# Causal layer of a four-layer graph network: pieces of 256 columns, two banks for h, b2 by a rank-one product, centred weights in the last step

## The edit

The two banks of h are now one for each half of 256 columns, and each h product is issued twice, on 256 columns. The second effects bank is copied out in two pieces. The first relu stays with ScalarE, the second goes to VectorE. b2 is put into the v banks by a product of a constant 1/64 matrix with b2 (high part in 64 rows, rest in 64 rows), and the split of v reads the v banks themselves, without the addition on VectorE. The product with w12 moves between the two effects products; in the first step the transposes of v and the product that gives w12 go there. In the last step the weights are w2 less their row means, and x + b2, centred, is prepared in the first step, so that the sums come out centred and the sum and centring of the norm go.

```diff
-        h_ps, vT_ps = [pb(f"h_ps{i}", [128, 512]) for i in range(2)], pb("vT_ps", [128, 512])
+        h_ps, vT_ps = [pb(f"h_ps{i}", [128, 256]) for i in range(2)], pb("vT_ps", [128, 512])
...
+            pool.memset(share_raw[:, :], 1.0 / 64).then_inc(b2_set, 1)
+            pool.wait_ge(b2_set, 1)
+            pool.tensor_copy(share[:, :], share_raw[:, :]).then_inc(b2_set, 1)
+            pool.tensor_copy(b2_hl[:, :], k.b2_b[:, :]).then_inc(b2_set, 1)
+            pool.wait_ge(b2_set, 3)
+            pool.tensor_tensor(b2_hl[64:128, :], k.b2_b[64:128, :], b2_hl[64:128, :].bitcast(F32), ALU.subtract).then_inc(b2_set, 1)
...
         @block.tensor
         def _(pe):
+            def effects(step, c):
+
+                wait(pe, e_done, 3 * step - 2 + c + (c == 1))
+                for n in range(NT):
+                    i, t = n // 2, 4 * (n % 2) + n // 2
+                    if c == 0 and n % 4 == 0:
+                        pe.wait_ge(v_lo, 2 * step + n // 4 + 1)
+                    last = pe.matmul(e_ps[c][:, :], v_hl[:, i, n % 2, :, :].rearrange("p a f -> p (a f)"), k.adjT[:, t, HALVES[c]],
+                                     start=(n == 0), stop=(n == NT - 1))
+                last.then_inc(e_f, 1)
+
             pe.transpose(w2T_ps, k.w2[:, :], k.ident[:, :])
             pe.matmul(bias_ps, k.w1v[:, :], k.b2[:, :], start=True, stop=True).then_inc(w2T_f, 1)
             keep_busy(pe, e_ps[0][:, :], k.ones, 3)
-            pe.wait_ge(given_set, 1)
-            for i in range(4):
-                last = pe.transpose(vT_ps[:, tile(i)], v[:, i, :, :].rearrange("p c f -> p (c f)"), k.ident[:, :])
-            last.then_inc(vT_f, 1)
             for step in range(STEPS):
-
-                for c, ch in enumerate(HALVES):
-                    wait(pe, e_done, 2 * step - 1 + c)
-                    for n in range(NT):
-                        i, t = n // 2, 4 * (n % 2) + n // 2
-                        if c == 0 and n % 4 == 0:
-                            pe.wait_ge(v_lo, 2 * step + n // 4 + 1)
-                        last = pe.matmul(e_ps[c][:, :], v_hl[:, i, n % 2, :, :].rearrange("p a f -> p (a f)"), k.adjT[:, t, ch],
-                                         start=(n == 0), stop=(n == NT - 1))
-                    last.then_inc(e_f, 1)
-
+                effects(step, 0)
+                if step == 0:
+                    for i in range(4):
+                        last = pe.transpose(vT_ps[:, tile(i)], v[:, i, :, :].rearrange("p c f -> p (c f)"), k.ident[:, :])
+                    last.then_inc(vT_f, 1)
+                    pe.wait_ge(bias_done, 1)
+                    pe.matmul(w12_ps, w2T[:, :], k.w1v[:, :], start=True, stop=True).then_inc(w12_f, 1)
+                else:
+
+                    pe.wait_ge(w12_done, 1)
+                    for n, cols in enumerate(COLS):
+                        last = pe.matmul(h_ps[n][:, :], w12[:, :], h[:, cols], start=True, stop=False)
+                    last.then_inc(h_used, 1)
+                effects(step, 1)
                 if step == 0:
                     pe.wait_ge(vT_done, 1)
-                    pe.matmul(h_ps[0][:, :], k.w1v[:, :], vT[:, :], start=True, stop=False)
-                for c, ch in enumerate(HALVES):
-                    pe.wait_ge(e_done, 2 * step + c + 1)
-                    last = pe.matmul(h_ps[step % 2][:, :], k.w1e[:, c, :], eff[:, ch], start=False, stop=(c == 1))
-                last.then_inc(h_f, 1)
-                if step == 0:
-                    pe.wait_ge(w2T_done, 1)
-                    pe.matmul(w12_ps, w2T[:, :], k.w1v[:, :], start=True, stop=True).then_inc(w12_f, 1)
+                    for n, cols in enumerate(COLS):
+                        pe.matmul(h_ps[n][:, :], k.w1v[:, :], vT[:, cols], start=True, stop=False)
+                pe.wait_ge(e_done, 3 * step + 1)
+                for n, cols in enumerate(COLS):
+                    pe.matmul(h_ps[n][:, :], k.w1e[:, 0, :], eff[:, cols], start=False, stop=False)
                 for n in range(2):
-                    pe.wait_ge(h_done, 2 * step + n + 1)
-                    wait(pe, v_done, 2 * step - 1 + n)
+                    pe.wait_ge(e_done, 3 * step + 2 + n)
+                    pe.matmul(h_ps[n][:, :], k.w1e[:, 1, :], eff[:, 512 + 256 * n:768 + 256 * n], start=False, stop=True).then_inc(h_f, 1)
+                if step < LAST:
+                    pe.wait_ge(b2_set, 4)
+                    for n in range(2):
+                        pe.matmul(v_ps[n][:, :, :, :].rearrange("p i c f -> p (i c) f"), share[:, :],
+                                  b2_hl[:, :].unsqueeze(1).broadcast_to([128, 4, F]), start=True, stop=False, skip_group_check=True)
+                else:
+                    pe.wait_ge(base_set, 6)
+                weights = w2_centred if step == LAST else k.w2
+                for n, relu in enumerate((h_done, h_late)):
+                    pe.wait_ge(relu, step + 1)
                     for i in range(2):
-                        last = pe.matmul(v_ps[n][:, i, :, :].rearrange("p c f -> p (c f)"), h[:, tile(2 * n + i)], k.w2[:, :],
-                                         start=True, stop=True)
+                        last = pe.matmul(v_ps[n][:, i, :, :].rearrange("p c f -> p (c f)"), h[:, tile(2 * n + i)], weights[:, :],
+                                         start=(step == LAST), stop=True, skip_group_check=True)
                     last.then_inc(v_f, 1)
-                if step == 0:
-                    pe.wait_ge(w12_done, 1)
-                if step < STEPS - 1:
-                    pe.matmul(h_ps[(step + 1) % 2][:, :], w12[:, :], h[:, :], start=True, stop=False).then_inc(h_used, 1)
 
         @block.scalar
         def _(act):
@@ -1607,28 +1631,27 @@
                     if step == 0:
                         act.wait_ge(given_set, 1)
                     else:
-                        act.wait_ge(v_done, 2 * step - 1 + n)
-                    act.activation(part(v_hl[:, :, :, 0, :], n), part(v, n), ACT.Copy).then_inc(v_hi, 1)
+                        act.wait_ge(v_f, 2 * step - 1 + n)
+                    act.activation(part(v_hl[:, :, :, 0, :], n), part(v, n) if step == 0 else v_ps[n][:, :, :, :],
+                                   ACT.Copy).then_inc(v_hi, 1)
                 if step == 0:
+                    act.wait_ge(w2T_f, 1)
+                    act.activation(w2T[:, :], w2T_ps, ACT.Copy)
+                    act.activation(b1_next[:, :], bias_ps, ACT.Identity, bias=k.b1[:, 0:1]).then_inc(bias_done, 1)
                     act.wait_ge(vT_f, 1)
                     act.activation(vT[:, :], vT_ps[:, :], ACT.Copy).then_inc(vT_done, 1)
-                    act.wait_ge(w2T_f, 1)
-                    act.activation(w2T[:, :], w2T_ps, ACT.Copy).then_inc(w2T_done, 1)
-                    act.activation(b1_next[:, :], bias_ps, ACT.Identity, bias=k.b1[:, 0:1]).then_inc(bias_done, 1)
-                for c, ch in enumerate(HALVES):
-                    act.wait_ge(e_f, 2 * step + c + 1)
-                    act.activation(eff[:, ch], e_ps[c][:, :], ACT.Copy).then_inc(e_done, 1)
-                act.wait_ge(h_f, step + 1)
-                for n in range(2):
-                    cols = slice(256 * n, 256 * n + 256)
-                    if step == 1 and n == 0:
-                        act.wait_ge(bias_done, 1)
-                    bias = k.b1 if step == 0 else b1_next
-                    wait(act, h_used, step)
-                    act.activation(h[:, cols], h_ps[step % 2][:, cols], ACT.Relu, bias=bias[:, 0:1]).then_inc(h_done, 1)
-                if step == 0:
                     act.wait_ge(w12_f, 1)
                     act.activation(w12[:, :], w12_ps, ACT.Copy).then_inc(w12_done, 1)
+                act.wait_ge(e_f, 2 * step + 1)
+                act.activation(eff[:, HALVES[0]], e_ps[0][:, :], ACT.Copy).then_inc(e_done, 1)
+                act.wait_ge(e_f, 2 * step + 2)
+                for cols in COLS:
+                    act.activation(eff[:, 512 + cols.start:512 + cols.stop], e_ps[1][:, cols], ACT.Copy).then_inc(e_done, 1)
+                if step == 1:
+                    act.wait_ge(bias_done, 1)
+                wait(act, h_used, step)
+                act.wait_ge(h_f, 2 * step + 1)
+                act.activation(h[:, COLS[0]], h_ps[0][:, :], ACT.Relu, bias=(b1_next if step else k.b1)[:, 0:1]).then_inc(h_done, 1)
             for q in range(2):
                 norm.squares(act, q)
 
@@ -1643,16 +1666,40 @@
                 for n in range(2):
                     dve.wait_ge(v_hi, 2 * step + n + 1)
                     dve.wait_ge(given_set, 1)
-                    dve.tensor_tensor(part(v_hl[:, :, :, 1, :], n), part(v, n), part(v_hl[:, :, :, 0, :], n).bitcast(F32),
-                                      ALU.subtract).then_inc(v_lo, 1)
-                for n in range(2):
-                    dve.wait_ge(v_f, 2 * step + n + 1)
```

(56 more changed lines are left out.)

## What the kernel has to compute

```python
def _L3_gnn_ref(causal_vars, adj_matrix, intervention_value, W1, b1, W2, b2, intervention_idx):
    v = causal_vars.at[:, intervention_idx].set(intervention_value)
    for _ in range(3):
        effects = jnp.einsum('nm,bmd->bnd', adj_matrix, v)
        h = jnp.concatenate([v, effects], axis=-1)
        h = jax.nn.relu(jnp.einsum('bnk,dk->bnd', h, W1) + b1)
        v = jnp.einsum('bnk,dk->bnd', h, W2) + b2
    return v
...
x = _layernorm(x + _L3_gnn_ref(x, adj, ..., 0), axis=-1)
```

## Where the time went without the edit

| what | value |
|---|---|
| time, median of 3 runs | 476.99 us (476.31 to 477.93) |
| the profiled execution's own time | 477.37 us |
| its span, slowest core (core 3) | 475.6 us |
| spans of the 8 cores | 468.6 to 475.6 us, mean granted clock 0.953 to 0.933 |
| the causal layer within it | from 436.9 us to the end |
| busy shares of the span | PE 88%, PEld 66%, DVE 77%, ACT 71%, POOL 51% |

### One profiled run, no edit

How to read it: one execution, slowest core, us unless ns; L and a number is a source line. 1 busy time by engine, 2 the same in 40 slices (tenths; PEclk the granted TensorE clock), 3 DMA queues, 4 the chain that set the end, 5 groups by cost and what they waited for, 6 DMA issues and landing times. The chain is left out here.

```text
span 475.6 us, 6395 instructions; the slowest of 8 cores (468.6 to 475.6 us)
## 1 busy us (share of the span) xinstructions
PE 416.8 (88%) x2178; PEld 314.8 (66%) x2178; DVE 368.2 (77%) x591; ACT 335.7 (71%) x522; POOL 240.9 (51%) x191
## 2 busy tenths in 40 slices
PE   6897899989979999999999999999988876893991
PEld 4545568767766787878787878788745665632650
DVE  6776969999658989899998989899747877736113
ACT  4477898899537888889898989889746842862331
POOL 3549899995016064646666665656726004451001
PEclk9667999999859999999999999999999996996997
DMA  5996200000000011011111100111000000000000
GB/s 99 281 197 127 60 2 1 0 1 0 2 0 0 24 22 24 23 24 24 22 22 24 17 11 18 24 24 23 24 1 0 1 0 2 1 0 1 0 0 22
DMA packets 14242, 13.68 MB, mean 29 GB/s; under 512 B 8642, under 2 KB 9858, under 8 KB 14210
## 3 DMA queue, kind: packets, MB, share of 16 engines
q1 hardware_dynamic: 11906, 6.99, 8.1%
q0 software_dynamic: 2304, 6.29, 5.8%
HBM read 15.08 MB, written 0.29 MB: 32 GB/s over the span
## 5 line engine op out<-in xcount | busy, mean ns | idle before, releaser
L1073 DVE TENSOR_TENSOR heads_PTl<-heads_T_ps,heads_PTh 128x512 fp32r<-128x512 f32 x128 | 83.9, 688 | 8.5 <-ACT heads_PTh L966 8.5
L1068 DVE CUSTOM_DVE_ANT_0 heads_neg<-heads_S_ps,program_mask 128x1024 f32<-128x1024 f32 x64 | 77.8, 1219 | 9.3 <-PE heads_S_ps L871 8.5
L975 ACT ACTIVATE heads_P<-heads_neg,heads_nmax 128x1024 f32<-128x1024 f32 x64 | 74.2, 1160 | 12.8 <-DVE heads_nmax L1068 10.3
L966 ACT ACTIVATE heads_PTh<-heads_T_ps 128x512 fp32r<-128x512 f32 x128 | 69.1, 590 | 13.4 <-PE heads_T_ps L883 13.3
L269 POOL TENSOR_TENSOR first_y<-first_y,first_e 128x1024 f32<-128x1024 f32 x31 | 73.4, 2393 | 4.3 <-ACT first_e L527 3.8
L871 PE MATMUL heads_S_ps<-heads_x_cols,heads_y_st 128*128 128x512 f32 x256 | 70.7, 399 | 3.3 <-DVE heads_y_st L1031 2.6
L883 PE MATMUL heads_T_ps<-program_ident,heads_P 128*128 128x128 f32 x512 | 68.4, 274 | 2.0 <-DVE heads_PTl L1073 2.0
L883 PEld LDWEIGHTS heads_T_ps<-program_ident,heads_P 128*128 128x128 f32 x512 | 59.4, 140 | 13.1 <-DVE heads_PTl L1073 5.0
L871 PEld LDWEIGHTS heads_S_ps<-heads_x_cols,heads_y_st 128*128 128x128 f32 x256 | 47.1, 188 | 18.4 <-DVE heads_y_st L1031 5.6
L894 PE MATMUL heads_O_ps<-heads_PTh,heads_x_rows 128*128 128x512 f32 x128 | 56.1, 438 | 0.3 <-DVE heads_att L1042 0.3
L1019 POOL TENSOR_TENSOR heads_cat<-heads_pos,heads_leak 128x512 f32<-128x512 f32 x14 | 18.0, 1289 | 65.6 <-ACT heads_leak L991 65.6
(11 more groups left out here) (367 smaller groups left out, 807.6 us busy)
## 6 DMA issues: line engine op xcount, KB each, us to landing
program_adjT<-in_adjT_dram POOLq DMA_DIRECT2D x8, 512.0 KB, 10.0
heads_rB<-row_dram SPq DMA_DIRECT2D x15, 256.0 KB, 3.9
program_mask<-in_adj_dram POOLq DMA_DIRECT2D x8, 256.0 KB, 19.0
program_wT<-in_WhT_dram SPq DMA_DIRECT2D x2, 256.0 KB
program_w_twice<-in_L_gnn_Wh_dram SPq DMA_DIRECT2D x2, 256.0 KB
program_x<-in_x_dram SPq DMA_DIRECT2D x1, 256.0 KB, 2.9
first_y<-in_HT_dram SPq DMA_DIRECT2D x1, 256.0 KB, 5.8
first_raw_h<-in_H_dram SPq DMA_DIRECT2D x1, 256.0 KB, 6.9
```

What stands on the lines that cost most here:

```text
L966: act.activation(PTh[n % 4][:, :], t_bank(t_item(n // 8, n % 8))[:, :], ACT.Copy).then_inc(pt_hi, 1)
L975: act.activation(P[c % 2][:, i % 4, :], neg[i % 2][:, :], ACT.Exp, bias=nmax[:, i % 2, :], scale=-1.0, accum_out=den[c % 2][:, i % 4:i % 4 ...
L1068: dve.tensor_tensor_reduce(neg[i % 2][:, :], S_ps[r % 2][:, :], k.mask[:, i, :], -1.0, 3.0e38, ALU.add, ALU.min, nmax[:, i % 2, :]).then_i ...
L1073: dve.tensor_tensor(PTl[n % 4][:, :], t_bank(t_item(n // 8, n % 8))[:, :], PTh[n % 4][:, :].bitcast(F32), ALU.subtract).then_inc(pt_lo, 1)
```

## Timing with the edit

The kernel needs nearly the same time, 0.45% less.

| | before | after |
|---|---|---|
| time, median of 10 runs each | 476.31 us (475.82 to 477.93) | 474.60 us (473.39 to 475.38) |
| ratio | | 0.9955, 95% interval 0.9942 to 0.9967 |
| spans of the 8 cores, profiled execution | 468.6 to 475.6 us | 466.6 to 473.1 us |
| the causal layer on core 3, first product to end of the last scaling | 34.98 us | 32.79 us |
| the same, median of the 8 cores | 34.78 us | 32.55 us |

The kernel became 0.45% faster, 2.1 us by the ratio; the layer alone, read on each core, lost 2.2 us. The rest of the kernel is the same code, and the cores enter the layer at different times (430 to 437 us), so the length of the layer is the sharper measure in what follows.

The account below looks back on a forecast made before the run. The last layer was taken as one serial chain, bounded by what stands in line, not any engine's busy total; 1.2 + 0.9 + 2.0 - 1.7 - 0.3 = 2.1 us less, so 474.9 us, range 473.6 to 476.2 us.

Parts of the forecast that it names:

- The last step's end loses 2.0 us: Last step, first v addition to end of first spread: 3.6 us before, about 1.6 us after, so 2.0 us less.
- The first relu starts 0.4 us earlier in each of three steps, 1.2 us: Before each first relu: it waits for three quarters of the h products' 1.83 us, saving 0.4 us a step, 1.2 us.
- The addition of b2 leaves two boundaries, 0.9 us, and the rank-one products hide under the relu: Between steps: the 0.44 us addition leaves the chain at two boundaries, 0.9 us; rank-one products fill TensorE under the relu wait.
- The w12 product enters the chain, 0.86 us at two boundaries, 1.7 us: Between the effects products: formerly in the gap while v was split, it now adds about 0.86 us at two boundaries, 1.7 us.
- The product that makes w12 adds 0.3 us to the first step: In front of the first step's h: this product, 0.38 us, now stands there too and adds 0.3 us.
- The transposes only change place: In the layer's chain: the transposes only change place; the sum gives them no term.
- The way to end slower was a lower clock in denser steps: Three steps at clock 0.87 instead of 1.00: 3.1 us more, 478.0 us; chance of ending slower 0.05.

## Looking back

### Why the prediction was right

The forecast was 2.1 us less, from 476.99 to 474.9 us. The measured ratio of 0.9955 is 2.1 us less (1.6 to 2.8 by its interval), the median after is 474.6 us, and the causal layer, which is all that changed, went from 34.78 to 32.55 us (median of the 8 cores). The main cause is the end of the last step. With centred weights and a centred x + b2 prepared beforehand, VectorE no longer has eight operations on 256 columns between the last v products and the first spread, but three additions on 128 ahead of the first square; put into the old kernel alone, this part shortened the layer by 1.95 us and the kernel by 0.34%. All other parts together gave 0.30 us: with everything changed but the last step's end, the kernel's ratio to before was 0.9994, with an interval (0.9977 to 1.001) that holds no change. They are not idle; they cancel.

Term by term, with what the forecast said:

- *The last step's end loses 2.0 us.* It lost 1.96 us. Two prices in it were a little low: each addition on 128 columns was put at 0.25 us and took 0.284, and the spread was put at 0.34 us and takes 0.43 in the chain. The Trainium skill, in VectorE: DVE Perf Modes, section "The TRN2 errata", gives (N+151)/0.96 ns for an fp32 tensor_tensor of N elements, measured there at 512 and 2048. An estimate by it is 424 ns for 256 elements and 291 ns for 128; the traces have 424 and 284 ns, so it agrees within 3%. Halving an operation of this size saves a third of it.
- *The first relu starts 0.4 us earlier in each of three steps, 1.2 us.* From the end of the effects to the start of the v products the three steps lost 0.42 us (3.14 to 2.72), 0.43 us (2.38 to 1.95) and 0.36 us (2.38 to 2.02): 1.21 us. In the third, 0.1 us is lost again with the last step's part: without it the stretch took 1.92 us. With h in one bank and both relus on ScalarE again, the first step took its 3.14 us as before.
- *The addition of b2 leaves two boundaries, 0.9 us, and the rank-one products hide under the relu.* From the start of the v products to the start of the next effects each boundary went from 2.23 to 1.74 us, 0.98 us in all. With b2 added on VectorE again it was 2.23 us once more, and the v products began no earlier behind the effects (2.72 and 1.95 us with and without the rank-one products), so these cost the chain nothing.
- *The w12 product enters the chain, 0.86 us at two boundaries, 1.7 us.* In the chain after, it stands with 0.86 us in each. The forecast called that half of the 1.83 us of four passes, which would be 0.92; the same four passes take 1.73 us in the first step before, so the 1.83 us of the later ones hold 0.1 us that is not passes. Put back behind the v products, where TensorE waits for the split of v, the product freed 0.81 us at each boundary: the layer fell to 31.00 us and the kernel to 473.13 us. So this move gave away most of what the h split and b2 had gained.
- *The product that makes w12 adds 0.3 us to the first step.* It stands in the chain with 0.22 us.
- *The transposes only change place.* From the start of the layer through the first step, cores whose low clock ended equally late lost 0.68 to 0.69 us (12.67 to 11.99, 13.18 to 12.49). The h split, b2 and the product for w12 give 0.42 + 0.49 - 0.22 = 0.69 us there, so the transposes cost nothing. The medians (13.02 to 12.30 us) also hold the clock: on core 3 TensorE ran its first 5.4 us of the layer at 0.51 of full speed, the lower of its two levels (1.2 GHz), to which the clock had fallen while TensorE stood still for 7.3 us ahead of the layer, and at 1.00 (2.4 GHz) from 442 to 466 us. The Trainium skill, in TensorE: Matmul & The Clock Gate, section "What's actually happening", calls the low rate the default that activity lifts; the clock's fall in the idle stretch and its rise in the busy one agree. How much of the first step falls into it varies from core to core, from 4.1 to 5.3 us in both kernels.
- *The way to end slower was a lower clock in denser steps.* It did not come: the windows from 442 to 466 us show 1.00.

Added up, 1.96 + 1.21 + 0.98 - 1.72 - 0.22 is 2.21 us, against the 2.23 us that the layer lost. The terms that missed were off by less than 0.1 us each, in both directions.

One size expected of an experiment was clearly off. Moving the w12 product back was expected to free 0.5 to 0.6 us a boundary, from 0.57 us of idle time in front of the effects' matmuls; it freed 0.81. The matmul row counts its idle time from a modelled end. The weight loads stood still for 0.73 us there, and by the starts of the records the four passes delayed the effects by only 0.06 us.

The run times of the whole kernel were coarser than these differences. With the w12 product back, the layer is 3.8 us shorter than before and the kernel was 2.9 us faster (2.1 to 3.6); with b2's addition back they were 1.4 and 0.5 us. The code ahead of the layer is the same, and the cores enter the layer up to 7 us apart; whether that alone makes the difference was not tested.

### What to carry to other kernels

A change of many parts is forecast part by part: what leaves the serial chain, and what enters it. Here the parts, worth 0.2 to 2 us each, left 2.2 us, and one move that looked like mere order, an independent product taken out of a gap and put between two dependent stages, cost 1.6 us. Put independent TensorE work where the engine waits for another, and read the room from the starts of the records or from the idle time of the weight loads rather than from that of the matmuls: here it was 0.73 us by the loads and 0.57 by the matmuls, and 0.81 us came back. At the end of a kernel, where nothing overlaps any more, whatever can be centred, summed or added beforehand is worth its full length. And compare a stretch in which the clock changes only between cores where it changes at the same point: here the cores differed by 0.5 us in it, more than most of the parts.

### What the runs showed of the hardware

- TensorE work of 256 columns costs half of 512: four passes of 256 columns took 0.86 us in the chain, as two of 512 did, although the weights are loaded twice as often. The loads (0.19 us) hid behind the passes, which started 0.216 us apart.
- A product that follows another in a stream needs less than its busy time: 1.03 us busy for the w12 product, 0.86 us as a link of the chain.
- The relu of 256 columns on VectorE out of PSUM took 0.48 us, the same as on ScalarE (0.47 to 0.48 us).
